# Normalising a group of rows: a power per group, its place in each engine's order, and what is loaded and counted beside it

## The diff under test

The variance, the power and the shift get two buffers, so that a power no longer waits for the whole group before it to be normalised. In the units, GpSimd writes the tokens of unit u+1 ahead of the scatter of unit u-2, and adds the bias of unit u+2 behind the power of unit u+1. y is loaded and split in halves and ahead by a unit, the steps of choosing the expert are put between the residuals of VectorE, and one-hot rows and counts are bfloat16 with the first row of each expert in a tensor of its own. The expert biases are loaded and scaled later. The pads are issued from two engines. In the sorted tiles the power stands at the third row of a group instead of the fourth, the shift at VectorE's third row instead of its second, ScalarE normalises one row per row, 8 rows behind, instead of four in a burst, and the sending is 9 rows behind instead of 8.

```diff
@@ -1243,8 +1243,9 @@
...
-        before = sb("before", [P, P], F32)
-        all_ones = sb("all_ones", [P, P], F32)
+        before = sb("before", [P, P], BF16)
+        all_ones = sb("all_ones", [P, P], BF16)
+        first_row = sb("first_row", [P, E], BF16)
@@ -1268,14 +1269,14 @@
...
-        mean_var = sb("mean_var3", [P, UT, 2], F32)
-        var_eps, rstd, shift = (sb(n, [P, UT], F32) for n in ("var_eps3", "rstd3", "shift3"))
+        mean_var = sb("mean_var3", [P, 2, UT, 2], F32)
+        var_eps, rstd, shift = (sb(n, [P, 2, UT], F32) for n in ("var_eps3", "rstd3", "shift3"))
...
-        onehot = sb("onehot", [P, TILES, E], F32)
-        counted = sb("counted", [P, UT, E], F32)
+        onehot = sb("onehot", [P, TILES, E], BF16)
+        counted = sb("counted", [P, UT, E], BF16)
@@ -1319,14 +1321,14 @@
...
-            (b_exp[:, :, :], ins["L0_ffn_expert_b"].partition_broadcast(P)),
...
-        CONSTS = 3 * E + 2
+        CONSTS = 2 * E + 4
...
+        NORMAL_LAG, SEND_LAG, POWER_AT, SHIFT_AT = 8, 9, 2, 2
@@ -1339,9 +1341,12 @@
...
-            def load_y(u):
+            def load_y(u, half):
...
-                sp.dma_start(y_in, y_dram[b][:, :, h * UN:(h + 1) * UN]).then_inc(y_loaded, 16)
+                if u:
+                    sp.wait_ge(y_ready, (u - 1) * UT + (half + 1) * 2)
+                cols = slice(half * UN // 2, (half + 1) * UN // 2)
+                sp.dma_start(y_in[:, :, cols], y_dram[b][:, :, h * UN:(h + 1) * UN][:, :, cols]).then_inc(y_loaded[half], 16)
@@ -1360,19 +1366,23 @@
...
             sp.dma_start(dram.x_sorted[NULL_TILE], pad[:, :]).then_inc(padded, 16)
+            load_y(1, 0)
+            load_y(1, 1)
             for u in range(UNITS):
+                if u + 2 < UNITS:
+                    load_y(u + 2, 0)
+                    load_y(u + 2, 1)
+                    sp.wait_ge(r_ready, u * UT + UT)
+                    load_x1(u + 2)
                 if u + 1 < UNITS:
-                    sp.wait_ge(y_ready, u * UT + UT)
-                    load_y(u + 1)
                     sp.wait_ge(expert_ready, u + 1)
                     load_expert(u + 1)
-                if u + 2 < UNITS:
-                    sp.wait_ge(r_ready, u * UT + UT)
-                    load_x1(u + 2)
+                if u == 1:
+                    sp.dma_start(b_exp[:, :, :], ins["L0_ffn_expert_b"].partition_broadcast(P)).then_inc(bias_loaded, 16)
...
             sp.wait_ge(end_ready, 1)
-            for e in range(E):
+            for e in range(E // 2):
                 row = sp.value_load(end_at[:, e], min_val=0, max_val=E * EXPERT_ROWS - P)
@@ -1425,11 +1435,11 @@
...
-                if n > UNITS:
-                    pool.wait_ge(out_ready, (n - UNITS) * UT)
-                elif n:
-                    pool.wait_ge(x2_ready, n * UT)
-                pool.tensor_tensor(rstd[:, :], var_eps[:, :], const.minus_half[:, 0:UT], ALU.pow).then_inc(rstd_ready, 1)
+                if n > UNITS + 1:
+                    pool.wait_ge(out_ready, (n - UNITS - 1) * UT)
+                elif n > 1:
+                    pool.wait_ge(x2_ready, (n - 1) * UT)
+                pool.tensor_tensor(rstd[:, n % 2], var_eps[:, n % 2], const.minus_half[:, 0:UT], ALU.pow).then_inc(rstd_ready, 1)
@@ -1447,19 +1457,21 @@
...
             def step(u):
-                if u + 1 < UNITS:
-                    add_bias(u + 1)
-                    power(u + 1)
+                if X2R <= u + 1 < UNITS:
+                    tokens(u + 1)
                 if u >= 2:
                     scatter(u - 2)
-                if u + 2 < UNITS and u + 2 >= X2R:
-                    tokens(u + 2)
+                if u + 1 < UNITS:
+                    power(u + 1)
+                if u + 2 < UNITS:
+                    add_bias(u + 2)
...
             power(0)
+            add_bias(1)
             steps(step)
@@ -1475,13 +1487,13 @@
...
-            for j in range(SORTED_TILES + 2 * R):
+            for j in range(SORTED_TILES + SEND_LAG):
                 if j < SORTED_TILES:
                     begin_row(j)
-                if j % R == R - 1 and R <= j < SORTED_TILES + R:
+                if j % R == POWER_AT and R <= j < SORTED_TILES + R:
                     power(UNITS + j // R - 1)
-                if j >= 2 * R:
-                    send(j - 2 * R)
+                if j >= SEND_LAG:
+                    send(j - SEND_LAG)
@@ -1524,6 +1536,7 @@
...
+                pe.matmul(at, all_ones[:, :], first_row[:, :].unsqueeze(1).broadcast_to([P, UT, E]), start=False, stop=False)
@@ -1540,10 +1553,10 @@
...
+                if u + 1 < UNITS:
+                    project(u + 1, 2)
...
-                if u + 1 < UNITS:
-                    project(u + 1, 2)
@@ -1595,30 +1609,30 @@
...
-            def y_high(u):
-                act.wait_ge(y_loaded, 16 * (u + 1))
-                for t in range(UT):
+            def y_high(u, half):
+                act.wait_ge(y_loaded[half], 16 * (u + 1))
+                for t in range(half * 2, half * 2 + 2):
                     if u:
...
-            def normalise(n, row, done):
+            def normalise(n, t, row, done):
                 act.wait_ge(shift_ready, n + 1)
+                act.activation(row, row, ACT.Identity, scale=rstd[:, n % 2, t:t + 1], bias=shift[:, n % 2, t:t + 1])\
+                    .then_inc(done, 1)
+
+            def x2_normalise(u):
                 for t in range(UT):
-                    act.activation(row(t), row(t), ACT.Identity, scale=rstd[:, t:t + 1], bias=shift[:, t:t + 1])\
-                        .then_inc(done, 1)
-
-            def x2_normalise(u):
-                normalise(u, lambda t: row_unit(u)[:, t, 0:D], x2_ready)
+                    normalise(u, t, row_unit(u)[:, t, 0:D], x2_ready)
...
             def step(u):
-                if u + 1 < UNITS:
-                    expert_high(u + 1)
+                if u + 2 < UNITS:
+                    y_high(u + 2, 0)
                 for t in range(UT):
@@ -1627,27 +1641,36 @@
...
                 if u + 2 < UNITS:
-                    y_high(u + 2)
+                    y_high(u + 2, 1)
                 act.wait_ge(lt_psum, u + 1)
...
                 if u + 1 < UNITS:
-                    x2_normalise(u + 1)
+                    expert_high(u + 1)
                 if u:
                     exponentials(u - 1)
+                if u + 1 < UNITS:
+                    x2_normalise(u + 1)
+                if u == 3:
+                    act.wait_ge(bias_loaded, 16)
+                    act.activation(b_exp[:, :, :], b_exp[:, :, :], ACT.Copy, scale=WEIGHT).then_inc(bias_scaled, 1)
...
                 act.activation(wp[0][:, c, :], w_in[:, c, :], ACT.Copy, scale=WEIGHT).then_inc(wp_hi_ready, 1)
-            y_high(0)
+            y_high(0, 0)
+            y_high(0, 1)
             expert_high(0)
-            y_high(1)
-            act.wait_ge(weights_loaded, LOADED)
-            act.activation(b_exp[:, :, :], b_exp[:, :, :], ACT.Copy, scale=WEIGHT).then_inc(bias_scaled, 1)
+            y_high(1, 0)
+            y_high(1, 1)
             x2_normalise(0)
...
             exponentials(UNITS - 1)
+            act.wait_ge(end_ready, 1)
+            for e in range(E // 2, E):
+                row = act.value_load(end_at[:, e], min_val=0, max_val=E * EXPERT_ROWS - P)
+                act.dma_start(sorted_rows[bass.ds(row, P), :], pad[:, :]).then_inc(padded, 16)
@@ -1666,21 +1689,21 @@
...
             act.wait_ge(bias_scaled, 1)
-            for j in range(SORTED_TILES + R + 2):
+            for j in range(SORTED_TILES + NORMAL_LAG):
                 if j < SORTED_TILES:
...
                     gate_bias(j)
-                if j >= R + 2 and (j - R - 2) % R == R - 1:
-                    g = (j - R - 2) // R
-                    normalise(UNITS + g, lambda t: y_row[:, (g * R + t) % ROWS, :], out_ready)
+                if j >= NORMAL_LAG:
+                    i = j - NORMAL_LAG
+                    normalise(UNITS + i // R, i % R, y_row[:, i % ROWS, :], out_ready)
...
-            def aggregate(t):
-                dve.bn_aggr(mean_var[:, t, :], stats[:, t, :]).then_inc(mv_ready, 1)
+            def aggregate(n, t):
+                dve.bn_aggr(mean_var[:, n % 2, t, :], stats[:, t, :]).then_inc(mv_ready, 1)
@@ -1711,14 +1734,13 @@
...
-            def y_low(u):
-                for t in range(UT):
-                    cols = slice(t * P, (t + 1) * P)
-                    dve.wait_ge(y_hi_ready, u * UT + (t + 1))
-                    dve.tensor_tensor(y_t[1][:, :, cols], y_in[:, :, cols], y_t[0][:, :, cols], ALU.subtract)\
-                        .then_inc(y_ready, 1)
-
-            def residual(u):
+            def y_low(u, t):
+                cols = slice(t * P, (t + 1) * P)
+                dve.wait_ge(y_hi_ready, u * UT + (t + 1))
+                dve.tensor_tensor(y_t[1][:, :, cols], y_in[:, :, cols], y_t[0][:, :, cols], ALU.subtract)\
+                    .then_inc(y_ready, 1)
+
+            def residual(u, between):
```

(61 more changed lines are left out.)

## The program it belongs to

```python
x = layernorm(x + linear_attention(x))                      # x: (4, 1024, 512)
x = layernorm(x + (y_self + y_cross) @ Wp + bp)             # y: causal and cross attention, 16 heads
logits = xt @ router_w + router_b                           # xt: (4096, 512), 8 experts
probs = softmax(logits); gate = max(probs); idx = argmax(probs)
x = layernorm(x + gate * (xt @ expert_w[idx] + expert_b[idx]))
```

## Where the time went without the edit

| what | value |
|---|---|
| time, median of 3 runs | 3373.59 us (3373.4 to 3377.46) |
| the profiled execution: its own time, its span | 3374.43 us, 3372.8 us |
| busy in the span: PE, DVE, ACT, POOL | 92%, 61%, 50%, 56% |
| 3000 to 3060 us (units): busy us of 60: PE, DVE, ACT, POOL; granted clock | 53.00, 35.49, 28.67, 20.57; 0.94 |
| 3060 to 3120 us (units): the same | 46.60, 34.80, 25.03, 26.23; 0.97 |
| 3120 to 3180 us (between units and tiles): the same | 35.58, 21.71, 11.55, 23.69; 0.67 |
| 3180 to 3240 us (sorted tiles): the same | 48.64, 30.93, 24.98, 29.68; 0.93 |
| 3240 to 3300 us (sorted tiles): the same | 47.42, 28.11, 23.61, 29.32; 0.84 |
| powers of GpSimd (L1432) in the units end near | 3063.3, 3087.7, 3111.1, 3132.2 us |
| add_bias of a unit (L1424, 4 rows) | 4.96 us |
| powers of GpSimd in the tiles start at | 3236.36, 3254.47, 3273.76, 3291.91, 3311.24, 3329.39 us |
| one tile (3200 to 3350 us), mean ns: L1470 1192, L1475 1006 (POOL); L1852 748, L1695 694, L1836 680 (DVE); L1609 799, L1664 719, L1656 592 (ACT) | |

### One profiled run, no edit

The page is one execution under the profiler, slowest core; times in us unless marked ns, Lnnn a source line. Parts: engine busy times, 40 slices in busy tenths (PEclk is TensorE's granted clock), DMA queues, the critical chain, the costliest instruction groups (busy, mean ns, idle before and its releaser), DMA issues. The chain is left out here.

```text
span 3372.8 us, 60634 instructions
## 1 busy us (share of the span) xinstructions
PE 3091.7 (92%) x18361; PEld 1322.0 (39%) x18361; DVE 2061.2 (61%) x4131; ACT 1688.5 (50%) x3271; POOL 1875.6 (56%) x845
## 2 busy tenths in 40 slices
PE   6998998998997999999999999999999999578676
PEld 3444444444442333333333333333333333133342
DVE  5434433433437778787877777777777777065443
ACT  4232232222221666676767666666666666444243
POOL 2010010010003889897988888888979888734355
PEclk8999999999996999999999999999999999889787
DMA  5033032032136557555654665565456545355332
GB/s 191 13 139 97 26 140 83 32 142 75 44 140 157 102 116 154 123 105 111 148 114 102 135 130 110 114 147 123 98 120 145 114 104 111 94 207 163 126 101 75
DMA packets 198252, 385.20 MB, mean 114 GB/s; under 512 B 39101, under 2 KB 107631, under 8 KB 181938
## 3 DMA queue, kind: packets, MB, share of 16 engines
q1 hardware_dynamic: 171170, 228.20, 23.7%
q0 software_dynamic: 26768, 152.95, 20.8%
HBM read 166.57 MB, written 98.36 MB: 79 GB/s over the span
## 5 line engine op out<-in xcount | busy, mean ns | idle before, releaser
L975 POOL TENSOR_TENSOR pool_sum<-pool_sum,prob 128x2048 f32<-128x2048 f32 (+2 forms) x352 | 1430.1, 4063 | 205.1 <-ACT prob L1153 187.4
L1181 DVE TENSOR_REDUCE part_cross<-ps_max 128x1 f32<-128x400 f32 (+1 forms) x2048 | 1014.0, 563 | 284.4 <-PE ps_max L1029 281.4
L1153 ACT ACTIVATE prob<-ps_score 128x512 f32<-128x512 f32 (+4 forms) x1984 | 955.0, 571 | 409.1 <-PE ps_score L1044 316.8
L1029 PE MATMUL ps_max<-ks,qs 96*128 96x400 f16 (+5 forms) x2816 | 897.6, 340 | 19.9 <-DMA qs<-qc_scratch 16.0
L1044 PE MATMUL ps_score<-qs,ks 97*128 97x512 f16 (+4 forms) x2432 | 867.4, 367 | 34.5 <-issue 25.3
L1029 PEld LDWEIGHTS ps_max<-ks,qs 96*128 96x128 f16 x2816 | 274.9, 98 | 558.1 <-DVE part_cross L1181 289.5
L1181 DVE TENSOR_REDUCE part_self<-ps_max 128x1 f32<-128x512 f32 (+3 forms) x768 | 374.9, 546 | 118.6 <-PE ps_max L1029 82.2
L1063 PE MATMUL ps_y<-prob,vs 128*32 128x512 f32 (+4 forms) x3968 | 444.0, 561 | 0.0
L1044 PEld LDWEIGHTS ps_score<-qs,ks 97*128 97x128 f16 (+1 forms) x2432 | 239.6, 99 | 277.0 <-ACT prob L1153 100.6
L606 DVE SCALAR_TENSOR_TENSOR strips<-ps,b_heads,strips 128x512 f16<-128x512 f32 (+1 forms) x160 | 110.3, 703 | 197.7 <-ACT strips L512 197.6
L1153 ACT ACTIVATE pool_sum<-ps_score 128x512 f32<-128x512 f32 x256 | 140.1, 598 | 170.5 <-PE ps_score L1044 155.3
(11 more groups left out here) (257 smaller groups left out, 4326.7 us busy)
## 6 DMA issues: line engine op xcount, KB each, us to landing
dma_sum<-prob POOLq DMA_DIRECT2D x112, 1024.0 KB, 7.7
ks<-kc_scratch SPq DMA_DIRECT2D x51, 400.2 KB, 8.5
rec<-rec_scratch SPq DMA_DIRECT2D x256, 64.0 KB, 2.0
qs<-qc_scratch SPq DMA_DIRECT2D x102, 128.0 KB, 8.3
vs<-vc_scratch SPq DMA_DIRECT2D x17, 768.0 KB
kc_scratch<-strips SPq DMA_DIRECT2D x32, 400.2 KB, 3.0
vc_scratch<-v_out SPq DMA_DIRECT2D x48, 256.0 KB, 2.3
qs<-q_scratch SPq DMA_DIRECT2D x96, 128.0 KB, 4.9
```

What stands on the lines that cost most here:

```text
L975: pool.tensor_tensor(total[0:k, :, f:BANK], total[0:k, :, f:BANK], home(s)[0:k, :, f:BANK], ALU.add)\
L1029: last = pe.matmul(bank[:, 0:n_k], qs[a][p][0:HL, c, h, t * P:(t + 1) * P], ks[a][p][0:HL, h, k0:k0 + n_k], start=True, stop=True)
L1153: act.activation(home(s)[0:k, h, f:BANK], ps_score[0:k, n % SCORES, f:BANK], ACT.Exp, scale=SCALE / WEIGHT ** 2).then_inc(prob_ready, 1)
L1181: dve.tensor_reduce(part[a][:, u, i:i + 1], bank[:, 0:n_k], AX.X, ALU.max).then_inc(max_done, 1)
```

## Expected

Two serial rings, in the units and the sorted tiles, were taken as the bound, not an engine's load. Units 17, the stretch between 5 and tiles 47 sum to 69 us off 3373.6, about 3305; stated 3308 us, between 3290 and 3336.

## Measured

The edit saved 2.9% of the run time.

The changed kernel took 3276.47 us (median of 4, 3272.97 to 3279.28) against 3373.49 us beside it: ratio 0.971, interval 0.9694 to 0.9727, so 97 us less. The forecast was 3308 us with a range from 3290 to 3336: right in direction, and the gain was half as large again.

A forecast was written before the change was run, and what follows sets the result against it.

The forecast's parts named there:

- The ring of the sorted tiles: Sorted tiles: VectorE's 5.3 us power wait and GpSimd's 8.1 us normalising wait a group explain 4.65 against 3.03 us a tile.
- The term: Sorted tiles: 3.3 us a tile after the change; 40 tiles and the tail end at 3326 instead of 3373, 47 us.
- the tail behind them: Behind the 40 sorted tiles: a tail of 16 us, counted in the end at 3326 us.
- The clock: Sorted tiles: with TensorE rarely idle, its granted clock should rise from 0.80 to 0.93 towards 1.
- Four to five units at about 19.5 instead of 23.2 us give 16 to 20 us: Units: the gain from opening the ring there, with TensorE's work 19 us in a unit; taken as 17 us.
- GpSimd's ring of scatter, tokens, bias and residual: Units: scatter wait 6.23 us, bias 4.96 us, then VectorE's residual; with power and four scatters, the 24.4 us of a unit.
- The forecast's sum: Whole kernel: 17 + 5 + 47 = 69 us off 3373.6, about 3305; stated as 3308 us.
- The stretch between the last unit and the first tile: Between units and sorted tiles: bfloat16 counts and pads on two queues shorten it by about 5 us.
- The strongest way to the other side: Sorted tiles: later sends and reloads behind them stall each group by 8 us, about 3385 us; slower given 0.02.

## Review

### Why the prediction was wrong in size

The main cause of the 97 us: two stretches that were bound by rings of waits became bound by TensorE. A ring is a loop of engines, each held by the one before it, round to the first. All but the first few of the sorted tiles fell from 4.65 to 3.03 us each (54 us), five of the seven steps from unit to unit fell from 23.7 to 17.1 us on average (32 us), and the start of the stage took 7 us less. The forecast had 69 us in all.

- The ring of the sorted tiles was read rightly: VectorE waited 5.3 us a group for a power that stood behind a row of GpSimd, and GpSimd waited 8.1 us for four normalisings in a burst. With the tiles' order alone put back in the changed kernel, it took 3327.5 us instead of 3276.5; with only the places of power and shift put back, 3314.6. So the place gives 39 us, and the burst, with the send one row earlier, about 14 on top of it. The term was a little small: the forecast took 3.3 us a tile because a row is loaded after an earlier one is sent, but TensorE was busy 24.20 of 24.20 us over eight tiles, so that this reload had slack. That is 11 us over 40 tiles; the tail behind them was about 19 us instead of 16. 54 us came where 47 were forecast.
- The clock was forecast rightly: from 0.82 to 0.91 in groups of tiles before, where TensorE was busy 14.4 of 18.6 us, to 1.00 after, where it was busy all the time.
- **The step that failed is "Four to five units at about 19.5 instead of 23.2 us give 16 to 20 us".** The forecast took 17 us, and the stretch of the units gave 31.8. Counted by TensorE's transposes, the second to the sixth step from unit to unit took 26.5, 20.0, 24.0, 24.4 and 23.3 us before and 17.0, 17.0, 17.7, 17.0 and 17.0 after, 32.6 us less together. The first, 16.7 us, stayed as it was, and the last became 0.7 us longer. Two errors are in it. First, TensorE's work was taken from the kernel before, 19 us a unit, and the bfloat16 counts were priced only behind the last unit. They cut TensorE's work within each unit to 16.73 us: with float32 counts put back alone a unit took 18.68 us, the stretch 8.1 us more and the kernel 3283.7 us. That is 8.1 of the 14.8 us missed. The rest: even with float32 counts the five steps went down to about 18.7 us, not 19.5, and they came from 23.7 on average, not 23.2.
- Second, the reason given for the units, GpSimd's ring of scatter, tokens, bias and residual, was only one of four. With that order alone in the kernel before, it took 3378.7 us, where the kernel before took 3371.4 beside it. With the choice of the expert put among the residuals too: 3380.8. With the weights' split moved too: 3366.7. Only with y in halves, loaded ahead of the weights, did it take 3342.5 us, and a unit 19.0. Each ring hid the next, of nearly the same length. In the changed kernel, GpSimd's order put back alone costs 37 us, and the weights' split put back alone 44 us. The place of the choice was not put back alone, and the second buffer of power and shift was not tried alone. The forecast's sum was not ruined by this, because the change opens all four, but its explanation would have promised 16 to 20 us for one that gives none.
- The stretch between the last unit and the first tile gave 5.2 us, as forecast. What of that is the second queue of pads wasn't tried alone, so its agreement with the forecast may be luck. In the chain before, the eight pads' loads of a register and issues run from 3159.4 to 3168.8 us; after, the chain ends in the landing of the last scatter instead, 9.33 us.
- The start was left out. The load of the experts' biases, 2 MB, stood among the first loads; with it moved away, the first expert's weights land in 9.7 to 10.8 us in six kernels, and in 14.5 to 15.2 us in the five that load it early. Splitting y between the residuals lets the first projection begin two rows earlier, about 3.5 us by the chains: with y in halves and the biases still loaded early, the start took 31.9 us, against 34.4 before and 27.0 in the changed kernel. The place of the biases' load was not changed alone.
- The strongest way to the other side, that sends one row later would stall the reloads by 8 us a group, did not come: between 3150 and 3265 us no engine waits for a load.

### What to carry to other kernels

A unit of 24 us with 19 us of work on its busiest engine was held by rings of waits here, and opening the ring that the chain shows is worth only the distance to the next one. Write down the rings before pricing a part (who waits for whom across the engines' program orders, transfers and their issuing queue among them), and price a change by the longest ring that it leaves. When all are open, the busiest engine's own work sets the period, and it has to be taken with the change's savings in it.

### What the runs showed of the hardware

A shift on VectorE of 128x4 elements takes 150 to 162 ns when GpSimd runs no sum beside it, also while GpSimd issues a scatter (before, 3065.61 us: 0.15 us). Beside a sum of GpSimd it took 1.22 us in the first three units before. In the changed kernel its median over both stretches is 1246 ns, since GpSimd now goes on with a sum behind most powers. Timeline after:

```profile
3189.61 1.51 DVE L1728 SCALAR_TENSOR_TENSOR shift<-mean_var,rstd 128x4 f32<-128x4 f32 x1
3189.98 1.11 POOL L1482 TENSOR_TENSOR work<-work,x_row 128x512 f32<-128x512 f32 x1
```

Both end at 3191.1 us (3189.61 + 1.51 and 3189.98 + 1.11): the small operation, whose two inputs are in SBUF, is recorded until the large one of GpSimd is done. The Trainium skill, page "SBUF — State Buffer", section "SBUF: two separate sides", says that a VectorE operation with two SBUF inputs and a GpSimd operation that reads SBUF take one port pair in turn, whole instruction by whole instruction, the other blocked. The trace agrees with its 1246 ns beside 151; which of the two had the ports first cannot be read from these records, as the shift's begins 0.37 us ahead of the sum's. It costs about 1.1 us a group of four tiles here, which VectorE has to spare at 20.16 of 24.20 us.

A small product with float32 operands of 128x128 and 128x32 is two records on TensorE before (L1532), and one with bfloat16 after (L1545). Four such products, at a granted clock of 1.00, timeline before:

```profile
3068.07 1.06 PE L1532 MATMUL ps<-counted,all_ones 128*128 128x32 f32 x8
```

Timeline after:

```profile
3059.10 0.25 PE L1545 MATMUL ps<-counted,all_ones 128*128 128x32 bf16 x4
```

The whole count of a unit takes 1.97 us before, with 8 products, and 0.38 us after, with 9. The Trainium skill, page "FP8 and Floating Point Precision", section "TensorE Precision Notes", says that true float32 goes through the array in 4 passes; the records here show two instructions a product, and the four products together fall by 4.2 times, by ends that are modelled.

In the kernel before with three parts changed (GpSimd's order, the place of the choice and that of the weights' split), SyncE issued three loads of 1 MB within 1 us: an expert's weights, x1, then y. They landed after a median of 5.4, 9.4 and 13.5 us (3020 to 3090 us), while the share of the DMA engines over a unit was 0.55 to 0.58. With GpSimd's order alone changed in it, y was issued 4.8 us behind x1 and landed in 4.9 us, at a share of 0.48 to 0.53. What stood ahead of y on the queue, and not the mean load of the DMA engines, made the difference here.
